# A gated feed-forward layer beside windowed differential attention: four stages in sequence, and one interleaved run after the projections

## The diff under test

There is one block. Weights come already laid out, so nothing of them is transposed on chip; the int32 weights are cast by 32 DMAs from memory to memory while the projections run. Heads are projected in pairs (even and odd halves of four heads in two banks), rotated by VectorE's products with a table and GpSimd's difference and sum, and stored in memory. Then gate, up, down and output products are 640 beats of 8 matmuls, and unit `u` of attention starts at beat `ub(u)`. Both score maps are scaled on GpSimd, added on VectorE for two units into one tile, and transposed by the DMA. Silu becomes tanh, with the rest of it in VectorE's evictions. `g` stays on chip, and the output is computed transposed.

```diff
-            with nc.Block("prep") as blk:
...
-            with nc.Block("ffn") as blk:
...
-                with nc.Block("proj") as blk:
...
-                with nc.Block("attn") as blk:
...
+BLK = [(0, 512), (512, 512), (1024, 512), (1536, 512), (2048, 128)]
+PBS = ([(0, j) for j in range(5)] + [(1, j) for j in range(5)]
+       + [(0, j) for j in range(5, 9)] + [(1, j) for j in range(5, 9)]
+       + [(2, j) for j in range(9)]
+       + [(b, j) for j in range(9) for b in (3, 4)])
+CONV_AT = {12 + i: i for i in range(32)}
...
+BEATS = []
+for _g in range(4):
+    for _m in range(24):
+        for _h in range(2):
+            BEATS += [("G", _g, _m, _h), ("U", _g, _m, _h)]
+    for _h in range(2):
+        for _i in range(8):
+            _m = _i if _h == 0 else 7 - _i
+            BEATS += [("D0", _g, _m, _h), ("D1", _g, _m, _h), ("D2", _g, _m, _h), ("O", _g, _m, _h)]
+NB = len(BEATS)
+NU = 256
+RL, RA, RT, LV = 3, 6, 7, 11
+def ub(u):
+    return (15 * u) // 8 if u < 64 else 121 + (5 * (u - 64)) // 2
...
+    wgu_i = ap("wgu_i", [24, 128, 2048], I32, "ExternalInput")
+    wd_i = ap("wd_i", [8, 128, 3072], I32, "ExternalInput")
...
+    def store_heads(i):
+        b, j = PBS[i]
+        tb, tn = BLK[b]
+        e.wait_ge(s_rq, i + 1)
+        for a in range(4):
+            src = eo[i % 3][32 * a:32 * a + 32, :, 0:tn]
+            if j < 8:
+                rows = scr_q[j // 4, 2 * (j % 4) + a // 2, 64 * (a % 2):64 * (a % 2) + 64, tb:tb + tn]
+                e.dma_start(out=rows.rearrange("(o d) t -> d o t", o=2),
+                            in_=src).then_inc(s_eo[i % 3], 16)
...
+    def transpose_pair(v):
+        qd = v // 2
+        if v == 0:
+            for s in range(3):
+                e.wait_ge(s_eo[s], EO_ALL[s])
+        if v % 2 == 0 and qd >= 2:
+            e.wait_ge(s_av, qd - 1)
+        e.wait_ge(s_A, 2 * v + 2)
+        e.dma_start_transpose(out=dT[qd % 2][:, 8 * (v % 2):8 * (v % 2) + 8, :],
+                              in_=d_sb[v % 2][:]).then_inc(s_T[v % 2], 16)
...
+    def convert(i):
+        if i >= 8:
+            e.wait_ge(s_cv[i % 8], 16 * (i // 8))
+        if i < 24:
+            e.dma_start(out=scr_gu[i], in_=wgu_i[i]).then_inc(s_cv[i % 8], 16)
+        else:
+            e.dma_start(out=scr_wd[i - 24].rearrange("p (a k) -> p a k", a=2),
+                        in_=wd_i[i - 24].rearrange("p (a k) -> p a k", a=2),
+                        max_dma_last_dim=6144).then_inc(s_cv[i % 8], 16)
+    def rotate(i):
+        tn = BLK[PBS[i][0]][1]
+        e.wait_ge(s_rv, i + 1)
+        if i >= 3:
+            e.wait_ge(s_eo[i % 3], EO_AFTER[i - 3])
+        e.tensor_tensor(eo[i % 3][:, 0, 0:tn], r12[i % 2][:, 0, 0:tn], r12[i % 2][:, 1, 0:tn],
+                        ALU.subtract)
+        e.tensor_tensor(eo[i % 3][:, 1, 0:tn], r34[i % 2][:, 0, 0:tn], r34[i % 2][:, 1, 0:tn],
+                        ALU.add).then_inc(s_rq, 1)
+    def scale_rows(u):
+        r = u % 4
+        e.wait_ge(s_rz, u + 1)
+        if u == 0:
+            e.wait_ge(s_lc, 4)
+        for h in range(2):
+            e.tensor_scalar(p_sb[r][:, h, 0, :], p_sb[r][:, h, 0, :], rz[:, r, 2 * h:2 * h + 1], CY,
+                            ALU.mult, ALU.mult)
+            ins = e.tensor_scalar(p_sb[r][:, h, 1, :], p_sb[r][:, h, 1, :],
+                                  rz[:, r, 2 * h + 1:2 * h + 2], lamt[:, 1:2], ALU.mult, ALU.mult)
+            if h == 1:
+                ins.then_inc(s_pl, 1)
...
+    for i in range(NPB):
+        if i in CONV_AT:
+            convert(CONV_AT[i])
+        rotate(i)
...
+    for b in range(NB + 20):
+        for u in U_AT.get(b - RL, []):
+            scale_rows(u)
...
+    def project(i):
+        b, j = PBS[i]
+        tn = BLK[b][1]
+        e.wait_ge(s_wp[j], 16)
+        e.wait_ge(s_ax, AUX["t", 4 * b + tn // 128 - 1] + 1)
+        if i >= 3:
+            e.wait_ge(s_rv, i - 2)
+        for o in range(2):
+            for k in range(8):
+                ins = e.matmul(ps[i % 3][:, o, 0:tn], w_pair[j][:, k, o, :],
+                               xna[XSLOT[b]][:, k, 0:tn], start=(k == 0), stop=(k == 7))
+                if o == 1 and k == 7:
+                    ins.then_inc(s_pj, 1)
+    def scores(u):
+        n, qt, c = unit(u)
+        ch = n + qt
+        if u < 2:
+            e.wait_ge(s_rv, NPB - 2 + u)
+        else:
+            e.wait_ge(s_p, u - 1)
+        if u % 8 == 0:
+            e.wait_ge(s_q[(ch // 2) % 2], 16 * (ch // 4 + 1))
+            for b in range((n + 1) // 4 + 1):
+                i = PB_OF[b, 8]
+                e.wait_ge(s_eo[i % 3], EO_AFTER[i])
+        for p in range(2):
+            for h in range(2):
+                ins = e.matmul(score_ps(u)[:, h, p, :],
+                               q_sb[(ch // 2) % 2][64 * h:64 * h + 64, p, c,
+                                                   128 * (ch % 2):128 * (ch % 2) + 128],
+                               k_sb[64 * h:64 * h + 64, p, 128 * n:128 * n + 256],
+                               start=(p == 0), stop=(p == 1))
+                if p == 1 and h == 1:
+                    ins.then_inc(s_s, 1)
+    def values(qd):
+        n = qd // 4
+        take_bank(RQ[qd])
+        e.wait_ge(s_T[0], 16 * (qd + 1))
+        e.wait_ge(s_T[1], 16 * (qd + 1))
+        dst = ring_bank(RQ[qd])
+        src = dT[qd % 2][:].rearrange("p (u h k) q -> p u h k q", h=2, k=2)
+        for kb in range(2):
+            for h in range(2):
+                ins = e.matmul(dst[64 * h:64 * h + 64, :], v_tm[:, n + kb, 64 * h:64 * h + 64],
+                               src[:, :, h, kb, :], start=(kb == 0), stop=(kb == 1))
+                if kb == 1 and h == 1:
+                    ins.then_inc(s_av, 1)
+    def gate_up(b, up):
+        g, m, half = BEATS[b][1:]
+        i = 24 * g + m
+        take_bank(RB[b][0])
+        if half == 0 and not up:
+            e.wait_ge(s_w[i % 3], 16 * (i // 3 + 1))
+            if m == 0:
+                e.wait_ge(s_xt[0], 64 * (g + 1))
+                e.wait_ge(s_xt[1], 64 * (g + 1))
+        for k in range(8):
+            ins = e.matmul(ring_bank(RB[b][0]), wgu[i % 3][:, 8 * up + k, :],
+                           xn_fm[:, k, 512 * half:512 * half + 512], start=(k == 0), stop=(k == 7))
+            if k == 7:
+                ins.then_inc(s_ff, 1)
...
+    for b in range(NB):
+        for u in U_AT.get(b, []):
+            scores(u)
+        for q in V_AT.get(b, []):
+            values(q)
+        kind = BEATS[b][0]
+        if kind == "G":
+            gate_up(b, 0)
+        elif kind == "U":
+            gate_up(b, 1)
+        elif kind == "O":
+            project_out(b)
+        else:
+            down(b, int(kind[1]))
...
+    def rope(i):
+        b, j = PBS[i]
+        tn = BLK[b][1]
+        e.wait_ge(s_pj, i + 1)
+        if j == 0:
+            e.wait_ge(s_tab[b % 2], 16 * (b // 2 + 1))
+        if i >= 2:
+            e.wait_ge(s_rq, i - 1)
+        src, tb = ps[i % 3][:, :, 0:tn], tab_sb[b % 2]
+        if j < 8:
+            e.tensor_tensor(r12[i % 2][:, :, 0:tn], src, tb[:, 1:3, 0:tn], ALU.mult)
+            e.tensor_tensor(r34[i % 2][:, :, 0:tn], src, tb[:, 0:2, 0:tn], ALU.mult).then_inc(s_rv, 1)
+        else:
+            e.scalar_tensor_tensor(r12[i % 2][:, :, 0:tn], src, 0.125, tb[:, 1:3, 0:tn],
+                                   ALU.mult, ALU.mult)
+            e.scalar_tensor_tensor(r34[i % 2][:, :, 0:tn], src, 0.125, tb[:, 0:2, 0:tn],
+                                   ALU.mult, ALU.mult).then_inc(s_rv, 1)
+    def combine(u):
+        v = u // 2
+        e.wait_ge(s_pl, u + 1)
+        if v >= 2:
+            e.wait_ge(s_T[v % 2], 16 * (v // 2))
+        e.tensor_tensor(d_sb[v % 2][:, 512 * (u % 2):512 * (u % 2) + 512].rearrange("p (h k) -> p h k", h=2),
+                        p_sb[u % 4][:, :, 0, :], p_sb[u % 4][:, :, 1, :], ALU.add).then_inc(s_A, 1)
+    def gate(b):
+        i = TH_OF[b]
+        e.wait_ge(s_th, i + 1)
+        e.scalar_tensor_tensor(hu[(b // 2) % 2][:], th[i % 2][:], 1.0, ring_bank(RB[b][0]),
+                               ALU.add, ALU.mult).then_inc(s_dr, 1)
+    def up(b):
+        g, m, half = BEATS[b][1:]
+        e.wait_ge(s_ff, FFN_OF(b) + 1)
+        e.wait_ge(s_dr, FFN_OF(b))
+        e.tensor_tensor(h_sb[:, m, 512 * half:512 * half + 512], ring_bank(RB[b][0]),
+                        hu[((b - 1) // 2) % 2][:], ALU.mult).then_inc(s_dr, 1)
...
+    def tanh(b):
+        i = TH_OF[b]
+        e.wait_ge(s_ff, FFN_OF(b) + 1)
+        if i >= 2:
+            e.wait_ge(s_dr, FFN_OF(TH_B[i - 2]) + 1)
+        e.activation(th[i % 2][:], ring_bank(RB[b][0]), AF.Tanh, bias=zbias[:],
+                     scale=HALF127 if BEATS[b][0] == "G" else CY).then_inc(s_th, 1)
...
```

More of the change, by code:

```diff
@@ L21 @@
 ACH = AW // 128
[L22 to L26, removed]
-EPS = 1e-5
[L28 to L49, removed]
@@ L52 @@
[L52 to L59, removed]
+EPS = 1e-5
+HALF127 = 0.5 / 127.0
+CY = 0.25 / 127.0 ** 3
```

(299 more changed lines are left out.)

1014 lines of the change are left out of this document (393 added, 621 removed).

## The program it belongs to

```python
xn = layernorm(x)
# attention: 16 heads of 64, 2 key/value groups, windows of 256 at steps of 128
q1, q2 = xn @ Wq1, xn @ Wq2;  k1, k2, v = xn @ Wk1, xn @ Wk2, xn @ Wv
q, k = [qe*cos - qo*sin, qe*sin + qo*cos]          # rotation, for q1, k1, q2, k2
lam = clip(exp(lq1 @ lk1) - exp(lq2 @ lk2) + 0.8, 0.1, 0.9)
a = softmax(q1w k1w^T / 8) vw - lam * softmax(q2w k2w^T / 8) vw    # per window
s = a.reshape(windows * 256, 1024)[:L] @ Wout + bout
# feed-forward: int32 weights in -127..127, scale 1/127, hidden size 3072
g = silu(down(silu(gate(xn)) * up(xn)))
out = x + s * g
```

## The kernel as it stood

| | us |
|---|---|
| time, median of 3 runs | 2792.54 (2735.68 to 2847.03) |
| span of the profiled execution, slowest core | 2724.0 (other cores from 2701.1) |
| TensorE busy | 1957.1 (72%) |
| VectorE busy | 1155.6 (42%) |
| ScalarE busy | 1040.7 (38%) |
| GpSimd busy | 694.1 (25%) |

### Profiler output for the unedited kernel

One profiled execution on the slowest core, in us unless ns is written; L12 is line 12 of the kernel. 1 busy time (PEld: TensorE's weight loads), 2 busy tenths in 40 slices (PEclk: granted clock), 3 DMA queues, 4 the chain that ended last, 5 costly groups with the idle time before them and its releaser, 6 DMA issues. The chain is left out here.

```text
span 2724.0 us, 34034 instructions; the slowest of 8 cores (2701.1 to 2724.0 us)
## 1 busy us (share of the span) xinstructions
PE 1957.1 (72%) x9479; PEld 833.4 (31%) x9479; DVE 1155.6 (42%) x2473; ACT 1040.7 (38%) x3026; POOL 694.1 (25%) x737
## 2 busy tenths in 40 slices
PE   3455999999898999899922666656666666666665
PEld 2232444444443444343411222222222222222222
DVE  2233212121212121201033333338888888888885
ACT  3454131322223131311144111136666666665653
POOL 1100000000000000000000222226666666666664
PEclk9999999999999999999955999985667676766676
DMA  8884424232324242424191000021211121111110
GB/s 155 168 144 138 140 101 147 93 132 101 130 100 134 94 146 93 145 80 139 62 205 42 1 1 0 0 61 33 93 47 47 47 92 48 47 47 71 69 47 32
DMA packets 74488, 236.53 MB, mean 87 GB/s; under 512 B 10434, under 2 KB 10435, under 8 KB 74052
## 3 DMA queue, kind: packets, MB, share of 16 engines
q1 hardware_dynamic: 50324, 172.52, 18.5%
q0 software_dynamic: 15024, 28.28, 7.0%
q10 hardware_dynamic: 8960, 33.56, 3.4%
HBM read 214.24 MB, written 46.14 MB: 96 GB/s over the span
## 5 line engine op out<-in xcount | busy, mean ns | idle before, releaser
L898 ACT ACTIVATE p_sb<-ps_s,negm 128x256 bf16<-128x256 f32 x1024 | 471.8, 473 | 334.7 <-DVE negm L828 334.3
L727 POOL TENSOR_SCALAR t_sb<-p_sb,lrz 128x256 bf16<-128x256 bf16 x512 | 485.1, 961 | 181.8 <-DVE lrz L837 181.8
L288 PE MATMUL ps_gu<-xn_fm,wgut 128*128 128x512 bf16 x1536 | 367.6, 382 | 81.4 <-DVE h_sb L353 42.2
L353 DVE TENSOR_TENSOR h_sb<-ps_gu,silu_g 128x512 bf16<-128x512 f32 x192 | 131.1, 690 | 559.7 <-ACT silu_g L384 559.7
L291 PE MATMUL ps_gu<-xn_fm,wgut 128*128 128x512 bf16 x1344 | 322.7, 380 | 0.0
L776 PE MATMUL ps_t<-ident_sb,d_sb 128*128 128x128 bf16 x1024 | 134.5, 275 | 259.8 <-DVE d_sb L847 259.8
L828 DVE TENSOR_REDUCE negm<-ps_s 128x4 f32<-128x1024 f32 x256 | 309.7, 1210 | 4.7 <-PE ps_s L762 4.4
L513 POOL DMA_DIRECT2D wq_sb<-wq x2 | 1.8, 895 | 1177.5 <-DMA scr_g<-g_stage 1177.5
L384 ACT ACTIVATE silu_g<-ps_gu,zbias 128x512 bf16<-128x512 f32 x192 | 130.0, 687 | 447.1 <-PE ps_gu L293 446.8
L847 DVE SCALAR_TENSOR_TENSOR d_sb<-p_sb,rz,t_sb 128x256 bf16<-128x256 bf16 x512 | 278.5, 583 | 4.3 <-POOL t_sb L727 2.0
L288 PEld LDWEIGHTS ps_gu<-xn_fm,wgut 128*128 128x128 bf16 x1536 | 140.3, 98 | 259.5 <-issue 116.6
...
## 6 DMA issues: line engine op xcount, KB each, us to landing
wgut<-scr_gu SPq DMA_DIRECT2D x192, 512.0 KB, 3.3
...
```

What stands on the lines that cost most here:

```text
L288: e.matmul(ps_gu[par][:], wt[:, k, :], fm[:, k, :], start=(k == 0), stop=(k == 7))
L353: e.tensor_tensor(h_sb[:, m, :], ps_gu[2 + m % 2][:], silu_g[m % 2][:], ALU.mult).then_inc(s_h, 1)
L727: ins = e.tensor_scalar(t_sb[u % 4][:, h, :], p_sb[u % 4][:, h, 1, :], lrz[:, (u // 2) % 4, i:i + 1], None, ALU.mult)
L898: ins = e.activation(p_sb[u % 4][:, h, p, :], ps_s[u % 2][:, h, p, :], AF.Exp, bias=negm[:, u % 4, i:i + 1], scale=1.0, accum_out=zs[:, (u ...
```

## A guess before measuring

The prediction took transfers to bound the projections and TensorE at full clock to bound the interleaved run. 298 (projections) + 1255 (run) + 60 (level engines) + 17 (start and drain) gave 1630 us, range 1510 to 1810.

## On the chip

The kernel now needs 39.9% less time.

The changed kernel takes 1643.45 us against 2735.68 before on the same chip, a ratio of 0.6011 (95% interval 0.6000 to 0.6023). The profiled execution has a span of 1641.4 us on its slowest core, core 5.

A forecast was written before the change was run, and what follows sets the result against it.

The forecast's parts named there:

- 1255 us plus 60: Interleaved feed-forward and attention run: 1255 us of TensorE matmuls at full clock, plus 60 us allowed for the first 121 beats.
- 5120 products at 0.213 us, scores, values: TensorE in the run: 640 beats of 8 products take 1091 us, scores 109 and values 55, at full clock.
- The 60 us: First 121 beats, with 64 units: TensorE (3.8 us a unit) and GpSimd (3.84) are level, so 60 us added.
- 984 us of scaling: GpSimd in the run: four tiles scaled a unit, 1024 x 0.961 us, 984 us in all, fitting within the run.
- VectorE's sums of two maps: VectorE in the run: 256 sums estimated at about 1 us each, part of 920 us of VectorE work.
- 298 us plus 17 for start and drain: Projections: 50 MB of transfers at 168 GB/s take 298 us; 17 us more for start and drain of the kernel.
- casts that gate GpSimd: Projections: memory-to-memory weight conversions gate GpSimd, which also rotates; products alone need 130 us, all transfers 298 us.
- 50 MB at 168 GB/s: Projections' transfers: 24 conversions of 1 MB, 13 MB of rows, 9 MB of stored heads, 4 MB of weights; 298 us.
- the run 46 us shorter than 1315: Not a numbered run: the interleaved feed-forward and attention stretch, forecast at 1255 us plus 60, took 46 us less than 1315.
- The other side: Attention units: DMA transposes and GpSimd hold each to 10 us, TensorE stalls at half clock, 2858 us; slower given 0.02.

## Afterwards

### Why the prediction was right: 1630 us forecast, 1643 measured, with two errors that cancel

**The main cause** is that attention's work now lies under a run of matmuls that TensorE bounds (the run: from the first gate product to the end). With every operation of the changed kernel kept, but the 256 attention units (128 query rows and 2 heads each) put between the up and the down products instead of among the feed-forward matmuls, the kernel took 2175 us: 531 of the 1092 us gained come from that order alone. With the units set apart their stretches took 684 us, TensorE about a third busy at 1.2 GHz; left out altogether they saved 155 us. So interleaving hides all of a unit but its TensorE time.

**Where the rest came from**, by the traces: preparation and projections took 233 + 460 us before (up to the first gate product, and from the end of the feed-forward stage to the first scores) and take 372 now, 321 less. The feed-forward stage took 1128 us; without units the run takes 1113 with the output products in it, 512 at 0.213 us or 109, so some 1004: 124 less. Attention took 902 us with its output products, and 684 + 109 when set apart in the changed kernel: 109 less. These parts are differences of traces, not runs of their own. The likely reasons were not tested one by one: casts beside the projections, no weight transposes and no permutation products for the first, fewer and cheaper operations in a unit for the last.

**The run, forecast 1255 us plus 60, took 1269.** The step "5120 products at 0.213 us, scores, values" held: TensorE was busy 1258 us of it at granted clock 1.00, its upper level, where in attention before it had gaps and a clock of about 0.7. The 60 us were an allowance for the first 121 groups of 8 matmuls, in which GpSimd was to have as much work per unit as TensorE; they were not needed, because of the next point.

**GpSimd, forecast 984 us of scaling, took 541.** The price of 961 ns was read from a scaling by one multiplication; the change does two multiplications in one instruction, at 484 and 573 ns. With one multiplication put back these took 936 and 928 ns, GpSimd was 97% busy in the dense part, and the time rose by 18 us only. So the mis-sized term was small in its effect, and engines level with each other cost less than was allowed. VectorE's sums of two maps, put at about 1 us, took 0.46, also without effect.

**The projections, forecast 298 us plus 17 for start and drain, took 372.** That transfers set their length was right: with 24 of the 32 weight casts left out the run began 103 us earlier (mean of the cores), with three quarters of the query heads' bytes not stored 29. The path in the forecast, casts that gate GpSimd, was not what the trace shows: GpSimd lost 1.7 us ahead of casts and 120.5 us in waits for stored heads to land, 26.9 with few casts. The size was wrong too: the trace has 156 GB/s over 372 us, 58 MB, where the sum had 50 MB at 168 GB/s. The sum had 24 casts at 1 MB; the trace counts what casts write, 19 MB for all 32. Left out of it were some 10 MB: the rotation tables (3.3), the output weights and the first loads of queries (2.1 each), the first feed-forward weights (1.6) and the keys (1.0). At 168 GB/s the 58 MB would be 345 us; the rest is the lower rate. In the first 43 us TensorE was busy 9.6 us; a 4 KB load of the bias landed only after 40 us, and VectorE waited 17.4 us for it ahead of the statistics of later rows.

**That the total came out within 1% is partly luck.** The projections were 57 us longer than the 315 forecast, the run 46 us shorter than 1315.

**The other side**, DMA transposes that hold a unit to 10 us, did not come: they landed after 3.1 us in the median, and the trace has 1.0 us in which a product with the values waited for one.
